# A 56-column GpSimd write behind each of 392 row gathers of a graph attention and expert kernel

### Which function is being tuned?

```python
x = x + gnn(layernorm(x), (src, dst), W, att_src, att_dst, bias)
x = x + ffn(layernorm(x), router_w, w1, b1, w2, b2)

def gnn(x, (src, dst), W, att_src, att_dst, bias):
    h = (x @ W).reshape(N, H, C)                     # N 3125, H 8, C 256
    a_src, a_dst = einsum(h, att_src), einsum(h, att_dst)
    e = leaky_relu(a_src[src] + a_dst[dst], 0.2)
    alpha = softmax of e over the edges of one dst
    return segment_sum(h[src] * alpha, dst).mean(axis=1) + bias

def ffn(t, ...):                                     # 8 experts, top 2
    for e in range(8):
        out += combine[:, e] * (gelu(t @ w1[e] + b1[e], approximate=False) @ w2[e] + b2[e])
```

### What was edited?

A new helper `pause` waits for the count that the last use of the semaphore `pool_chain` reached, raises the count by one, and writes zeros to the tile `job_i` (128 partitions by 56 int32), which signals `pool_chain`. `gather` calls it behind every indirect DMA, 392 times in all. The last reader of `job_i` (L761) comes ahead of all gathers, so that no later instruction reads what is written.

```diff
+            def pause():
+
+                pool.wait_ge(pool_chain, count[0])
+                count[0] += 1
+                pool.memset(job_i[:, :], 0).then_inc(pool_chain, 1)
+
...
                     pool.indirect_dma_start(rows[:, slot_of(b), :], None, node_table,
                                             bass.IndirectOffsetOnAxis(idx[:, b:b + 1], 0)).then_inc(got[got_of(g)], 16)
+                    pause()
```

### What did one profiled run look like?

The page is one execution under the profiler, slowest core; times in us unless marked ns, Lnnn a source line. Parts: engine busy times, 40 slices in busy tenths (PEclk is TensorE's granted clock), DMA queues, the critical chain, the costliest instruction groups (busy, mean ns, idle before and its releaser), DMA issues.

```text
span 966.7 us, 16160 instructions
## 1 busy us (share of the span) xinstructions
PE 678.1 (70%) x3776; PEld 610.9 (63%) x3777; DVE 640.5 (66%) x1830; ACT 363.9 (38%) x795; POOL 572.0 (59%) x613
## 2 busy tenths in 40 slices
PE   2749303466585754775548778599999998789994
PEld 1647303356474654775448768588888877668894
DVE  4778349276376873856868778647878878854563
ACT  3221202554472633432222210024343342876563
POOL 2027777777777777777777760134053153586786
PEclk9655555887787978867778888799999999999998
DMA  9274534977885967657575555189997865476763
GB/s 328 53 198 113 147 107 142 293 224 245 251 273 179 301 212 240 209 175 212 168 203 159 172 168 204 42 302 365 350 338 283 300 246 138 128 137 116 113 97 38
DMA packets 102458, 192.59 MB, mean 199 GB/s; under 512 B 22860, under 2 KB 61055, under 8 KB 101713
## 3 DMA queue, kind: packets, MB, share of 16 engines
q0 software_dynamic: 30176, 69.02, 29.4%
q1 hardware_dynamic: 57456, 79.26, 25.2%
q10 hardware_dynamic: 14720, 43.06, 11.6%
HBM read 129.20 MB, written 64.06 MB: 200 GB/s over the span
## 4 chain that ended last, share of the span: by engine, by line
PE 33%; DVE 22%; POOL 14%; issue 12%; DMA 11%; SPq 2%; DVEq 2%; ACT 1%; POOLq 1%; ACTq 1%; PEld 0%; PEldq 0%
PE banks L1202 15%; POOL ring L772 13%; PE banks L1063 11%; DMA out<-ring 7%; DMA ring<-node_table,idx 3%; PE banks L992 2%; PE banks L1072 2%; DVE banks L1482 2%; SPq L554 1%; DVE arena L1807 1%; DVE arena L1877 1%; PE banks L1242 1%; PE banks L1255 1%; DVEq L1851 1%; DVE piece_q L1482 1%
## 5 line engine op out<-in xcount | busy, mean ns | idle before, releaser
L772 POOL DMA_INDIRECT ring<-node_table,idx x392 | 386.6, 986 | 170.6 <-issue 111.3
L1063 PE MATMUL banks<-arena,ring 128*128 128x160 f32 x1568 | 265.1, 333 | 51.0 <-DVE arena L1877 31.4
L1063 PEld LDWEIGHTS banks<-arena,ring 128*128 128x128 f32 x1568 | 251.7, 217 | 62.7 <-issue 62.3
L1345 ACT COPY arena<-banks 128x400 f32<-128x400 f32 x200 | 88.5, 494 | 341.1 <-PE banks L1063 198.4
L1202 PE MATMUL banks<-ring 128*128 128x264 f32 x544 | 123.1, 386 | 0.0
L1202 PEld LDWEIGHTS banks<-ring 128*128 128x128 f32 x544 | 103.0, 190 | 17.4
L914 POOL DMA_INDIRECT out<-ring x56 | 89.0, 1589 | 29.2 <-DMA out<-ring 13.3
L1877 DVE TENSOR_TENSOR arena<-hot,banks 128x640 f32<-128x640 f32 x84 | 64.5, 813 | 59.6 <-PE banks L1063 59.6
L1242 PEld LDWEIGHTS banks<-ring 128*128 128x128 f32 x448 | 59.5, 201 | 23.6 <-DVE ring L2146 7.5
L1242 PE MATMUL banks<-ring 128*128 128x128 f32 x448 | 64.5, 290 | 13.5 <-issue 3.9
L1079 PE MATMUL banks<-ident,edge_e 128*128 128x128 f32 x25 | 7.1, 413 | 89.0 <-DVEq L1778 89.0
(11 more groups left out here) (421 smaller groups left out, 1043.6 us busy)
## 6 DMA issues: line engine op xcount, KB each, us to landing
agg_table<-arena ACTq DMA_DIRECT2D x100, 400.0 KB, 4.0
ring<-agg_table SPq DMA_DIRECT2D x25, 1600.0 KB, 8.8
ring<-slot_table SPq DMA_DIRECT2D x56, 130.0 KB, 2.5
ring<-node_table,idx POOLq DMA_INDIRECT x392, 2.9
near_hot<-dst_table SPq DMA_DIRECT2D x28, 192.0 KB
ring<-in_x SPq DMA_DIRECT2D x8, 640.0 KB, 10.3
ring<-in_L_gnn_W SPq DMA_DIRECT2D x4, 1024.0 KB, 9.2
arena<-in_L_ffn_w SPq DMA_DIRECT2D x16, 256.0 KB, 8.8
```

The source lines that it names most:

```text
L772: pool.indirect_dma_start(rows[:, slot_of(b), :], None, node_table, bass.IndirectOffsetOnAxis(idx[:, b:b + 1], 0)).then_inc(got[got_of(g)] ...
L1063: m = pe.matmul(columns[:, k, bass.ds(at * (UNIT * H), SPREAD * H)], lhs[:, k * P:(k + 1) * P], weights, start=False, stop=True, skip_grou ...
L1345: act.copy(stage[j][:, k * SLOTS * H:(k + 1) * SLOTS * H], views[k]).then_inc(drained, 1)
```

### How fast was the old version?

| what | value |
|---|---|
| median of three runs | 969.45 us (968.77 to 972.1) |
| the profiled execution's own time | 968.52 us |
| its span | 966.7 us |
| busy: TensorE, VectorE, GpSimd, ScalarE | 678.1, 640.5, 572.0, 363.9 us |
| gathers of line 772 | 392, busy 386.6 us, 986 ns each in the mean; idle before them 170.6 us, of it 111.3 under "issue" |
| gathers, first start to last start | 64.8 to 574.7 us |
| GpSimd busy, 300 to 450 us | 114.65 of 150 us |
| granted TensorE clock, 300 to 450 us | 0.78 |

### What was expected?

The prediction took GpSimd's gather rate, one per 1.25 us, to bound the gather stage. It summed 969.5 us + 70 us for 392 writes - 12 us absorbed to about 1027 us, range 976 to 1065 us.

### Did it help?

New time over old: 1.0073, so slower.

| | before | after |
|---|---|---|
| median | 969.45 us | 976.0 us (15 runs, 973.51 to 980.4) |
| ratio after to before | | 1.0073, 95% interval 1.0053 to 1.0094 |
| span of the profiled execution | 966.7 us | 976.3 us |

The kernel became slower by 0.7%, some 7 us, where 58 us were forecast. The ratios of the experiments compare with executions of the kernel before taken beside each run (medians 969.6 and 969.3 us) and are not quotients of the medians printed here. All ratios go by fast executions; the only slow one was an execution of the kernel with a one-byte write and the wait, which took 2284 us.

What follows compares the result with a forecast made beforehand.

Steps and rivals of the forecast that it cites:

- What bounds the stage: Between about 65 and 575 us GpSimd issues gathers back to back, one every 1.25 us; their rate bounds the stage.
- The wait for the write before is free: At each added write, the wait costs nothing, since the previous write's signal came a whole gather earlier.
- The failed step: Behind each gather, the 0.30 us gap starts over after the write; 0.18 us each, 70 us for 392.
- strongest rival: The write runs inside the 0.30 us gap between gathers; pace stays 1.25 us, kernel 969.5 us; chance of same 0.12.
- half-hidden form: Behind each gather, a partly hidden write costs 0.06 us, giving about 981 us; no chance of its own given.
- same: Outcome that the kernel's time does not change, given a chance of 0.12, against faster 0.04 and slower 0.84.
- The absorbed 12 us: In the last group's softmax, up to the end of aggregation, and the groups' balance, 12 us of delay are absorbed.
- No contention with VectorE that counts: Contention of the write with VectorE for SBUF, left out of the forecast, would give more than 1027 us; no chance given.

### Why was the prediction wrong?

**What bounds the stage: right.** The prediction said that between 65 and 575 us GpSimd issues 392 gathers back to back, one every 1.25 us, and that their rate sets the pace. The kernels bear it out. With a write of 128x56, 128x128 and 128x448 behind each gather the last gather starts 11.5, 34.0 and 137.1 us later than at 574.7 us, and the kernel takes 6.6, 26 and 128 us longer than its 969.5 us.

**The wait for the write before is free: right, as far as it was tried.** With a one-byte write per gather, gathers started 1.25 us apart with that wait and without it; the kernels took 971.5 and 969.3 us (medians of ten executions each, the intervals of their ratios to the kernel before overlap).

**The failed step: "I expect the 0.30 us gap to belong to the gather itself and to start over behind the write."** It made a write cost 0.18 us, its whole length and 0.03 us, and 392 of them 70 us. The trace after the change has the write of 0.16 us directly behind the gather and then a gap of 0.16 us, not 0.30: 1.278 us from gather to gather, 0.025 us more, 10 us in all. That is the main cause of the measured outcome: 0.14 us of a write lie in idle time that GpSimd had between two gathers anyway, and only what goes beyond it costs. Kernels with shorter, longer and more writes behind each gather show it. The columns are the end of the write and the start of the next gather, both counted from the end of the last gather, in the regular rows, and the kernel's time:

| behind each gather | write ends at | next gather starts at | kernel |
|---|---|---|---|
| nothing (before) | | 0.30 to 0.31 us | 969.45 us |
| one byte per partition | 0.12 us | 0.30 to 0.31 us | 971.5 us |
| two such bytes, overlapping | 0.14 us | 0.30 to 0.31 us | 968.3 us |
| 128x56, as in the change | 0.16 us | 0.32 to 0.33 us | 976.0 us |
| 128x128 | 0.22 us | 0.38 to 0.39 us | 995.3 us |
| 128x448 | 0.48 us | 0.65 to 0.66 us | 1097.7 us |
| 128x56, its own signal awaited | 0.16 us | 0.43 to 0.44 us | 1024.5 us |

All but the last row follow one rule: the later of 0.30 us and the write's end plus 0.16 or 0.17 us. The rule describes writes of the usual length; of the few that were recorded longer, those of the one-byte and 128x56 kernels do not follow it, as the last section shows. The change lies just past the corner at 0.14 us, which is why it costs so little. Even with the queue held until the write's own signal, the gap behind the write was 0.27 us, and gathers started 1.39 us apart, 0.13 us and not 0.18 more than before; so the forecast price was not met even there.

The rows could have warned. One kind of gap was read (gather behind gather, 0.30 us) and carried over to another pair (gather behind a small write), of which the trace before had no case without a wait for the write's signal. It had the case with that wait: behind a copy whose signal the queue awaits, the next indirect DMA starts 0.28 us after the copy's end, near the 0.27 us of the last row above.

```profile
737.92 0.44 POOL L896 COPY near_hot<-tags 128x3 f32<-128x3 f32 x2
738.63 1.01 POOL L900 DMA_INDIRECT slot_table<-arena,slots  x1 [0.28 <-POOL near_hot L896]
```

The prediction's strongest rival, that the write runs inside the gap and the kernel keeps 969.5 us, had the right mechanism. Its half-hidden form, 0.06 us each and about 981 us, was nearest. Together they should have had more weight than the chance of 0.12 for "same".

The diagram in the Trainium skill, Perfetto Trace Analysis, section "GPSIMD Engine Instruction", has the sequencer free for the next instruction as soon as it has pushed one, while that one still waits and executes. The trace fits that behind a small write: the next gather starts 0.16 us behind a write whose signal it does not await, and 0.27 us behind one whose signal it does. What the 0.16 us, and the 0.30 us from gather to gather, consist of is not shown by any run here.

**The absorbed 12 us: too large for this change.** The prediction took off 12 us for the slack in the last group and between the groups. In the profiled executions the last gather is 11.5 us later and the first multiplication by W 10.5 us later, so about 1 us was absorbed; in the three kernels with one-byte writes, whose pace did not change, the same difference lies between 1.1 us absorbed and 1.8 us added, so 1 us is hardly more than nothing. At larger shifts more was absorbed: with the 128x128 write 34.0 against 30.5 us, with the write's own signal awaited 63.8 against 57.1 us, with the 128x448 write 137.1 against 130.9 us. Slack of 6 to 7 us seems to exist, but a small delay does not use it up.

**No contention with VectorE that counts: right.** The gathers' mean rose only from 986 to 990 ns and VectorE's busy time from 640.5 to 642.2 us.

### What carries over to other kernels?

Idle time between two instructions of an engine belongs to that pair of instructions, not to the second one alone: before a small instruction is priced, look for the gap behind the same kind of pair, and if there is none, let the chance of a hidden cost weigh. In this kernel a small GpSimd write behind each gather is free up to 0.14 us and costs its excess beyond that, 392 times; for a 128x56 write, waiting for its own signal raised the cost from 7 to 55 us. Where one engine paces a stage, as GpSimd does here, even 0.025 us more per gather are passed on nearly whole.

### What did the runs show of the hardware?

- GpSimd's records do not simply add up. In the change, 13 writes are recorded with 0.26 to 0.37 us instead of 0.16, and yet the next gather starts 0.32 to 0.33 us behind the end of the last one, as it does with the others:

```profile
67.27 0.27 POOL L734 MEMSET job_i<- 128x56 int32 x1
67.59 1.08 POOL L778 DMA_INDIRECT ring<-node_table,idx  x1
...
71.47 0.16 POOL L734 MEMSET job_i<- 128x56 int32 x1
71.80 1.04 POOL L778 DMA_INDIRECT ring<-node_table,idx  x1 [0.16 <-issue]
```

  So it is with one-byte writes recorded with 0.21 to 0.36 us (0.30 to 0.32 us). But where the write's own signal is awaited, such a write has the next gather 0.54 us behind instead of 0.43, and with 128x128 writes one of 0.33 us has it 0.49 us behind instead of 0.38 (rows below): there the longer write does count. Why is open. The Trainium skill, Perfetto Trace Analysis, section "GPSIMD Engine Instruction", advises to take GpSimd's times from the distance between the starts of instructions and not from their spans. In the change that distance held where the recorded spans differed.

```profile
66.03 0.96 POOL L776 DMA_INDIRECT ring<-node_table,idx  x1 [0.27 <-POOL job_i L732]
66.99 0.28 POOL L732 MEMSET job_i<- 128x56 int32 x1
67.53 0.95 POOL L776 DMA_INDIRECT ring<-node_table,idx  x1 [0.27 <-POOL job_i L732]
```

```profile
217.10 0.95 POOL L779 DMA_INDIRECT ring<-node_table,idx  x1 [0.17 <-issue]
218.05 0.33 POOL L735 MEMSET wide_i<- 128x128 int32 x1
218.54 0.95 POOL L779 DMA_INDIRECT ring<-node_table,idx  x1 [0.16 <-issue]
```

- Two independent byte writes of 0.12 us start 0.02 to 0.03 us apart and together take 0.14 us.
- Awaiting a write's own signal lengthens the gap to the next gather from 0.16 to 0.27 us, 0.11 us per write.
